# Context attention loop: reciprocal root as the row maximum's factor, residual on VectorE, pieces split a slot later, normalisation before the values' copy

**Trace summary.** The page is one execution under the profiler, slowest core; times in us unless marked ns, Lnnn a source line. Parts: engine busy times, 40 slices in busy tenths (PEclk is TensorE's granted clock), DMA queues, the critical chain, the costliest instruction groups (busy, mean ns, idle before and its releaser), DMA issues. The chain is left out here.

```text
span 767.1 us, 18837 instructions
## 1 busy us (share of the span) xinstructions
PE 644.4 (84%) x6069; PEld 548.9 (72%) x6069; DVE 656.8 (86%) x1985; ACT 567.3 (74%) x1495; POOL 516.4 (67%) x608
## 2 busy tenths in 40 slices
PE   3535699999999999998656999999999999974697
PEld 2424588888888888887544888888888888863365
DVE  5989789998989988999668899999999999967577
ACT  6952588888888888888732788888788888883532
POOL 2672677777777777777634777777777777764323
PEclk9655999999999999999867899999999999996889
DMA  9401010011111111101020000000000000000000
GB/s 317 138 0 35 22 29 29 29 30 29 29 30 29 35 31 29 30 29 30 15 3 14 9 8 8 9 13 11 9 9 9 9 8 9 12 6 29 0 29 28
DMA packets 36480, 22.55 MB, mean 29 GB/s; under 512 B 10912, under 2 KB 34592, under 8 KB 36128
## 3 DMA queue, kind: packets, MB, share of 16 engines
q1 hardware_dynamic: 36384, 21.35, 9.6%
HBM read 20.29 MB, written 1.05 MB: 28 GB/s over the span
## 5 line engine op out<-in xcount | busy, mean ns | idle before, releaser
L1667 DVE SCALAR_TENSOR_TENSOR rope_b<-ps,w_xkv,const 64x256 f32<-64x256 f32 x256 | 123.8, 483 | 8.2
L1764 POOL TENSOR_TENSOR qkT<-rope_a,qkT 128x512 f16<-128x512 f32 x64 | 74.1, 1158 | 55.2 <-ACT qkT L1585 55.2
L1476 PE MATMUL ps<-hT,w_fqkv 128*128 128x256 f16 x768 | 98.1, 279 | 2.8 <-DVE hT L247 1.5
L1056 ACT ACTIVATE prob<-prob,exp_bias,small 128x192 f32<-128x192 f32 (+1 forms) x128 | 75.6, 592 | 21.9 <-DVE exp_bias L1214 21.8
L1757 POOL TENSOR_TENSOR rope_a<-rope_a,rope_b 128x512 f32<-128x512 f32 x64 | 81.7, 1276 | 13.6 <-DVE rope_b L1667 13.6
L1476 PEld LDWEIGHTS ps<-hT,w_fqkv 128*128 128x128 f16 x768 | 76.9, 100 | 13.4 <-DVE hT L247 1.9
L942 PE MATMUL ps<-probT,vpair 128*128 128x128 f16 (+1 forms) x768 | 64.2, 234 | 5.7 <-DVE oT L1232 5.7
L942 PEld LDWEIGHTS ps<-probT,vpair 128*128 128x128 f16 x768 | 56.3, 98 | 10.0 <-issue 6.3
L1592 ACT ACTIVATE prob<-prob,neg_max 128x128 f32<-128x128 f32 (+1 forms) x128 | 56.7, 443 | 9.1 <-DVE neg_max L1678 9.1
L1663 DVE SCALAR_TENSOR_TENSOR rope_a<-ps,w_xkv,const 128x256 f32<-128x256 f32 x128 | 61.3, 479 | 1.7 <-PE ps L1476 1.6
L1360 POOL TENSOR_TENSOR w_fqkv<-xn,w_fqkv 128x256 f16<-128x256 f32 x48 | 32.2, 671 | 43.9 <-ACT w_fqkv L1081 39.3
(11 more groups left out here) (228 smaller groups left out, 1888.2 us busy)
## 6 DMA issues: line engine op xcount, KB each, us to landing
w_fo<-in_L_xattn_wq SPq DMA_DIRECT2D x2, 1024.0 KB, 9.2
w_fo<-in_L_xattn_wo SPq DMA_DIRECT2D x2, 1024.0 KB, 5.7
piece<-in_L_ffn_wq SPq DMA_DIRECT2D x16, 128.0 KB, 2.2
piece<-in_L_ffn_wk SPq DMA_DIRECT2D x16, 128.0 KB, 2.2
piece<-in_L_ffn_wv SPq DMA_DIRECT2D x16, 128.0 KB, 2.2
piece<-in_L_ffn_wo SPq DMA_DIRECT2D x16, 128.0 KB, 2.1
piece<-in_L_ffn_we SPq DMA_DIRECT2D x32, 64.0 KB, 1.9
x<-in_x SPq DMA_DIRECT2D x2, 512.0 KB, 5.7
```

Of the source, the lines that this page charges most:

```text
L1056: nc.scalar.activation(m.prob[:, j % 2, a0:a1], m.prob[:, j % 2, a0:a1], ACT.Exp, bias=m.exp_bias[:, j % 2, t:t + 1], scale=rq[:, j, t:t + 1],
L1476: last = nc.tensor.matmul(bank(j % 2, 256 * i, 256 * i + 256), m.w_fqkv[:, w, c, i, bass.ds(h * HD, HD)], hT[:, a, c, bass.ds(b * S, S)], ...
L1667: nc.vector.scalar_tensor_tensor(out=rope_b[to, j % 2, cols], in0=bank(j % 2)[of, cols], scalar=bias[of, i, h:h + 1], in1=sinT[of], op0=AL ...
L1764: nc.gpsimd.tensor_tensor(m.qkT[:, j % 2, 1], rope_a[:, j % 2], m.qkT[:, j % 2, 0], ALU.subtract).then_inc(s["qlo"], 1)
```

**Old kernel.**

| | before |
|---|---|
| median of 3 runs | 770.75 us (767.78 to 770.77) |
| profiled execution, its own time | 768.89 us |
| profiled execution, span | 767.1 us |
| TensorE matmul busy | 644.4 us (84%) |
| VectorE busy | 656.8 us (86%) |
| ScalarE busy | 567.3 us (74%) |
| GpSimd busy | 516.4 us (67%) |

**Task.**

```python
x = x + _L0_xattn_ref(_layernorm(x), ctx_2048, ctx_2048)
x = x + _L0_ffn_ref(_layernorm(x), ...)
x = x + _L1_xattn_ref(_layernorm(x), ctx_2048, ...)   # the context loop
x = x + _L1_ffn_ref(_layernorm(x), ...)

def _L1_xattn_ref(x, h_ctx_kv, wq, wk, wv, wo, wk_ctx, wv_ctx, q_norm_w, k_norm_w):
    # 16 heads, 4 key/value heads, 128 features each
    q, k, v = x @ wq, x @ wk, x @ wv
    q = rms_norm(q, q_norm_w); k = rms_norm(k, k_norm_w)      # x * rsqrt(mean(x*x) + eps) * w
    k_ctx = rms_norm(h_ctx_kv @ wk_ctx, k_norm_w); v_ctx = h_ctx_kv @ wv_ctx
    q = q * cos + rotate_half(q) * sin
    k = k * cos + rotate_half(k) * sin
    k_full, v_full = concat([k_ctx, k]), concat([v_ctx, v])    # repeated for 4 heads each
    scores = einsum('blhd,bmhd->bhlm', q, k_full) * scale + mask
    probs = softmax(scores)
    out = einsum('bhlm,bmhd->blhd', probs, v_full)
    return out.reshape(B, L, 16 * 128) @ wo
```

**Patch.** The row maximum's operation multiplies scores by rq and takes a minimum, with tables of negated sign, so that it writes negated scaled scores and their minimum; the exponential then has the constant scale -1 and the minimum as its bias, and the operation that made exp_bias is gone. The mask is negated, and the next stage builds its own. The residual is one VectorE operation that reads PSUM, in slot 2, and the ScalarE copy and GpSimd addition are gone. GpSimd splits each piece one slot later; the high halves of pieces 0 and 1 are made on GpSimd, of pieces 2 and 3 on ScalarE, both in slot 1. On ScalarE the normalisation comes before the copy of the values in slot 0.

```diff
--- before.py
+++ after.py
...
@@ -806,8 +803,8 @@
     squares = [m.h[:].rearrange("p t d -> p (t d)")[:, 512 * i:512 * i + 512] for i in range(2)]
     s_stats = sem("x1_stats_next")
     s_nw, s_tab, s_pre, s_turned = sem("x1_nw"), sem("x1_tab"), sem("x1_pre"), sem("x1_turned_tables")
-    K = ("q", "sq", "rq0", "rq", "ra", "rb", "rope", "qT", "qhi", "qlo", "score", "max", "bias", "exp", "inv", "norm", "sqs",
-         "pT", "phi", "plo", "o", "ohi", "olo", "wo", "wo_out", "x",
+    K = ("q", "sq", "rq0", "rq", "ra", "rb", "rope", "qT", "qhi", "qlo", "score", "max", "exp", "inv", "norm", "sqs",
+         "pT", "phi", "plo", "o", "ohi", "olo", "wo", "x",
          "k", "v", "ksq", "rk0", "rk", "ka", "kb", "krope", "vhi", "vlo", "kT", "khi", "klo",
          "load0", "load1", "load2", "load3", "wfull", "whi", "whi_pool", "wlo")
     s = {k: sem("x1_" + k) for k in K}
...
@@ -949,7 +946,7 @@
                 pe.wait_ge(s["olo"], k + 1)
                 pe.wait_ge(s["ohi"], k + 1)
                 if j == 0:
-                    done(pe, s["wo_out"], n)
+                    done(pe, s["x"], n)
                 for t in range(2):
                     for i, (a, w) in enumerate(PASSES):
                         last = nc.tensor.matmul(bank(5, 256 * t, 256 * t + 256),
...
@@ -1050,11 +1047,11 @@
 
             def exponent(n, j):
                 k = 4 * n + j
-                act.wait_ge(s["bias"], k + 1)
+                act.wait_ge(s["max"], 2 * k + 2)
                 done(act, s["inv"], k - 1)
                 for t, (a0, a1) in enumerate(halves_of_scores):
                     nc.scalar.activation(m.prob[:, j % 2, a0:a1], m.prob[:, j % 2, a0:a1], ACT.Exp,
-                                         bias=m.exp_bias[:, j % 2, t:t + 1], scale=rq[:, j, t:t + 1],
+                                         bias=m.neg_max[:, j % 2, t:t + 1], scale=-1.0,
                                          accum_out=m.row_sum[:, j % 2, t:t + 1]).then_inc(s["exp"], 1)
 
             def prob_norm(n, j):
...
@@ -1085,12 +1082,6 @@
                 act.wait_ge(s["o"], k + 1)
                 done(act, s["wo"], k - 1)
                 nc.scalar.activation(m.oT[:, j % 2, 0], ps_o, ACT.Copy).then_inc(s["ohi"], 1)
-
-            def group_out(n):
-
-                act.wait_ge(s["wo"], 4 * n + 4)
-                act.wait_ge(s["x"], n + 1)
-                nc.scalar.activation(group_sum, bank(5), ACT.Copy, scale=1.0 / WS).then_inc(s["wo_out"], 1)
 
             def slots(n):
                 more, beyond = n + 1 < N, n + 2 < N
...
@@ -1102,15 +1093,11 @@
                         q_hi(n, 1)
                     if j == 2 and more:
                         q_hi(n + 1, 0)
-                    if j == 2 and n >= 1:
-                        group_out(n - 1)
                     if j == 3 and beyond:
                         k_squares(n + 2)
                     prob_hi(n, j)
                     if more or j < 3:
                         exponent((k + 1) // 4, (k + 1) % 4)
-                    if j == 0 and more:
-                        v_hi(n + 1)
                     if j == 1 and more:
                         k_hi(n + 1)
                     if j == 2 and more:
...
@@ -1119,8 +1106,11 @@
                         q_squares(n + 2, 0)
                     if more or j < 3:
                         prob_norm((k + 1) // 4, (k + 1) % 4)
-                    if j % 2:
-                        piece_hi(n, j)
+                    if j == 0 and more:
+                        v_hi(n + 1)
+                    if j == 1:
+                        piece_hi(n, 2)
+                        piece_hi(n, 3)
 
             m.ln_hi(act, ln, 0, 2)
             nc.scalar.preload_act_table(ACT.Exp)
...
@@ -1138,7 +1128,6 @@
                 slots(n)
             out_hi(N - 1, 2)
             out_hi(N - 1, 3)
-            group_out(N - 1)
 
 
         @block.vector
...
@@ -1188,7 +1177,7 @@
             def q_sum(n, jp):
                 kp = 2 * n + jp
                 dve.wait_ge(s["sq"], kp + 1)
-                done(dve, s["exp"], 4 * kp - 4)
+                done(dve, s["max"], 4 * kp - 4)
                 sums = rq[:, 2 * jp:2 * jp + 2].rearrange("p h t -> p t h")
                 nc.vector.tensor_reduce(sums, squares[jp].rearrange("p (t h d) -> p t h d", t=2, h=2), AX.X,
                                         ALU.add).then_inc(s["sqs"], 1)
...
@@ -1204,15 +1193,13 @@
                 k = 4 * n + j
                 dve.wait_ge(s["score"], k + 1)
                 done(dve, s["pT"], k - 1)
+                done(dve, s["exp"], 2 * k - 2)
+                dve.wait_ge(s["rq"], 2 * n + j // 2 + 1)
                 nc.vector.memset(m.max_gate[:], 0.0)
                 for t, (a0, a1) in enumerate(halves_of_scores):
-                    nc.vector.tensor_tensor_reduce(m.prob[:, j % 2, a0:a1], bank(2, a0, a1), m.mask[:, a0:a1], 1.0, -3e38,
-                                                   ALU.add, ALU.max,
+                    nc.vector.tensor_tensor_reduce(m.prob[:, j % 2, a0:a1], bank(2, a0, a1), m.mask[:, a0:a1],
+                                                   rq[:, j, t:t + 1], 3e38, ALU.add, ALU.min,
                                                    m.neg_max[:, j % 2, t:t + 1]).then_inc(s["max"], 1)
-                dve.wait_ge(s["max"], 2 * k + 2)
-                dve.wait_ge(s["rq"], 2 * n + j // 2 + 1)
-                nc.vector.scalar_tensor_tensor(out=m.exp_bias[:, j % 2], in0=m.neg_max[:, j % 2], scalar=-1.0,
-                                               in1=rq[:, j], op0=ALU.mult, op1=ALU.mult).then_inc(s["bias"], 1)
 
             def row_inv(n, j):
                 k = 4 * n + j
...
@@ -1231,6 +1218,13 @@
                 dve.wait_ge(s["ohi"], k + 1)
                 nc.vector.tensor_tensor(m.oT[:, j % 2, 1], ps_o, m.oT[:, j % 2, 0],
                                         ALU.subtract).then_inc(s["olo"], 1)
+
+            def residual(n):
+                dve.wait_ge(s["wo"], 4 * n + 4)
+                done(dve, s["x"], n)
+                rows = x[:, bass.ds(n // G * 2, 2), :].rearrange("p t d -> p (t d)")
+                nc.vector.scalar_tensor_tensor(out=rows, in0=bank(5), scalar=1.0 / WS, in1=rows, op0=ALU.mult,
+                                               op1=ALU.add).then_inc(s["x"], 1)
 
             def slots(n):
                 more, beyond = n + 1 < N, n + 2 < N
...
@@ -1244,6 +1238,8 @@
                         q_lo(n, 1)
                     if j == 1 and more:
                         v_lo(n + 1)
+                    if j == 2 and n >= 1:
+                        residual(n - 1)
                     if j == 2 and more:
                         q_lo(n + 1, 0)
                     if j == 3 and more:
...
@@ -1268,12 +1264,12 @@
             dve.wait_ge(s_nw, 32)
             cos = m.cst("cos").rearrange("p (t d) -> p t d", t=2)
             sin = m.cst("sin").rearrange("p (t d) -> p t d", t=2)
-            for dst, w, tab, f in ((m.tab_cos[:, :, 0], 0, cos, HD ** -0.5), (m.tab_cos[:, :, 1], 0, cos, HD ** -0.5),
+            for dst, w, tab, f in ((m.tab_cos[:, :, 0], 0, cos, -HD ** -0.5), (m.tab_cos[:, :, 1], 0, cos, -HD ** -0.5),
                                    (tabk_cos[:, 1:3], 1, cos, 1.0)):
                 gain = norm_w[:, w].unsqueeze(1).broadcast_to([P, 2, HD])
                 nc.vector.scalar_tensor_tensor(out=dst, in0=gain, scalar=f / WS, in1=tab,
                                                op0=ALU.mult, op1=ALU.mult).then_inc(s_tab, 1)
-            for dst, w, f in ((m.tab_sin[:, :, 0], 0, HD ** -0.5), (m.tab_sin[:, :, 1], 0, HD ** -0.5),
+            for dst, w, f in ((m.tab_sin[:, :, 0], 0, -HD ** -0.5), (m.tab_sin[:, :, 1], 0, -HD ** -0.5),
                               (tabk_sin[:, 1:3], 1, 1.0)):
                 for t in range(2):
                     gain = norm_w[:, w].rearrange("p (a d) -> p a d", a=2)[:, ::-1, :]
...
@@ -1300,7 +1296,8 @@
             out_lo(N - 1, 2)
             out_lo(N - 1, 3)
 
-            dve.wait_ge(s["x"], N - G + 1)
+            residual(N - 1)
+            dve.wait_ge(s["x"], N - G)
             m.ln_row_stats(m.x, EARLY, s_stats)
 
 
...
@@ -1353,15 +1343,16 @@
                     hi, lo = (m.w_fo[:, hl, n] for hl in range(2))
                 done(pool, s["wlo"], k)
                 nc.gpsimd.tensor_tensor(full, w, scale, ALU.mult).then_inc(s["wfull"], 1)
-                if j % 2 == 0:
+                if j < 2:
                     nc.gpsimd.tensor_tensor(hi, w, scale, ALU.mult).then_inc(s["whi_pool"], 1)
                 pool.wait_ge(s["wfull"], k + 1)
-                pool.wait_ge(s["whi" if j % 2 else "whi_pool"], 2 * n + j // 2 + 1)
+                pool.wait_ge(s["whi_pool" if j < 2 else "whi"], 2 * n + j % 2 + 1)
                 nc.gpsimd.tensor_tensor(lo, full, hi, ALU.subtract).then_inc(s["wlo"], 1)
 
             def slots(n):
                 more, beyond = n + 1 < N, n + 2 < N
                 for j in range(4):
+                    k = 4 * n + j
```

(22 more changed lines are left out.)

**Predicted.** The prediction took TensorE to set the context loop's pace, with only its idle time to be won. Its terms, 8 + 5 + 4 + 1 = 18 us off 770.75, gave 753 us, range 744 to 763.

**After the run.** New time over old: 0.9654, so faster.

| | before | after |
|---|---|---|
| median | 769.92 us | 743.21 us (741.31 to 744.04) |
| ratio to before | | 0.9654, 95% interval 0.9625 to 0.9683 |
| profiled execution, span | 767.1 us | 741.2 us |
| busy TensorE, VectorE | 644.4, 656.8 us | 636.3, 639.0 us |
| busy ScalarE, GpSimd | 567.3, 516.4 us | 550.7, 500.2 us |

The 769.92 us are the median of four runs; the three shown ahead of the prediction gave 770.75 us. The kernel is 26.7 us (3.5%) faster, a little more than the range of the prediction allowed (744 us at the least). The group's length is the distance between the starts of GpSimd's rope sum of slot 3: 121.59 to 346.45 us over twelve groups before, 120.04 to 325.25 us after.

What follows compares the result with a forecast made beforehand.

Steps and rivals of the forecast that it cites:

- The bound: Context loop: TensorE sets the pace, busy 54.66 of 60 us, so at most about a tenth can be won.
- exp_bias and the order of ScalarE: Chain from score to normalisation: removing exp_bias and normalising before the values' copy saves 8 us plus 5 us.
- TensorE's wait for the normalisation: Before the turn of the probabilities: 8.4 us of TensorE idle, most of it to go, counted as 8 us.
- smaller waits: TensorE's waits for VectorE, perhaps 9 us: about 5 us to go, since VectorE reaches its key rows earlier.
- The residual against the rope products: Third slot, ahead of the query rope: residual about cancels removed exp_bias, so only about 4 of 13.1 us go.
- The end of the stage: Stage end: one operation replaces ScalarE's and GpSimd's 591 and 1266 ns, saving about 1 us.
- The way to the slower side: Maximum waits for reciprocal root, VectorE carries residual: 0.4 us lost per 64 slots, about 778 us; slower by over 0.5%: 0.03.

**Why the prediction was wrong by its size.**

The direction was right, and it was 9.8 us too careful: 753 us forecast, 743.21 us measured.

- **The bound.** The prediction said that TensorE sets the pace of the loop and that its idle times can be struck off one by one, each with a part of the change. Before the change most of them were symptoms of a closed chain through the engines that looked less busy. GpSimd's rope sum held VectorE's exp_bias until it ended (254.04 and 254.07 us in the trace), that held ScalarE's exponential and, behind it, the high half of a weight piece, and GpSimd waited for that half (34.8 us for one piece, 17.4 for the other, between 130 and 380 us) with all its queue up to the next rope sum behind it. The main cause of the measured outcome is that the removal of exp_bias opened this chain. Built up in one order, the change goes like this: the kernel before took 769.92 us; with the new order of ScalarE alone 767.4; with exp_bias removed as well 748.14, which is 19.3 of the 26.7 us, and there GpSimd waits again for VectorE before its rope sum (2.2 us in all between 130 and 330 us, none in the kernel before); with the residual on VectorE as well 742.36; with the pieces moved as well, the kernel after, 743.21. The group went from 18.74 to 17.10 us, and TensorE is busy 58.24 of 60 us.
- **That it was a chain and not exp_bias alone** is shown with exp_bias kept. In the kernel before with the new order (767.4 us), the residual taken from GpSimd and ScalarE gave 758.15 us, and ScalarE's high halves made earlier in their slots, with no work taken away, gave 761.09 us; a closed chain had been expected to give about 758 and about 760. In the kernel after, the residual put back left 742.08 us, no loss.
- **exp_bias and the order of ScalarE, put at 13 us together.** This term was mis-sized: 8 us for TensorE's wait for the normalisation and 5 for smaller waits. The two together took the kernel from 769.92 to 748.14 us, 21.8 us, as exp_bias also stood in the chain that made the rope sum late. An operation of the kind of exp_bias put back in the kernel after cost only 8.0 us (751.17 us): there GpSimd no longer waits for ScalarE's high halves, so the chain does not close, and the exponential stayed cheap. Removing exp_bias also made the exponential cheaper, 501 ns instead of 592 on average, as its factor is a constant; the prediction had no term for this, and how much of the 19.3 us it is worth was not measured.
- **The wait for the normalisation** in slot 1 hangs on the copy of the values. With only this copy put back ahead of the normalisation, the kernel after took 754.0 us, 10.8 more, and slot 1 was again 5.07 us long, not 4.25. The copy waits 0.96 us for an attention product and then takes about 0.9 us. In the kernel before the same edit gave about 2 us: slot 1 fell by 0.60 us and slot 3 grew by 0.54, as the closed chain kept the length of the group.
- **The wait in slot 0** (4.66 us before, 4.25 after) hangs on exp_bias: it stayed at 4.66 in the three kernels that kept exp_bias and changed other parts, and the operation put back in the kernel after made it 4.48. That is 0.41 us per group, 6.6 us in 16 groups, where the prediction had 5 us of smaller waits.
- **Why 566 ns for two elements.** exp_bias stretched to the end of GpSimd's rope sum or of its addition for the keys when it began beside one, up to 1.22 us, ending 0.01 to 0.03 us after it. The Trainium skill, in SBUF — State Buffer, Who interferes with whom, says that a VectorE instruction with two SBUF inputs contends with a GpSimd instruction that reads SBUF, that the sharing is an exclusive lock, and that the order of issue decides who blocks. The trace agrees for these two additions. It does not for GpSimd's power operation of four columns, 1.02 us long, which reads SBUF too: exp_bias, begun 0.37 us after it, took 0.16 us and ended while it still ran. There the measurement decides, with the reserve that spans on GpSimd are rough.
- **The residual against the rope products.** This step failed outright: it held that 0.68 us of residual on VectorE about cancels the removed exp_bias ahead of the rope products, so that only 4 of 13.1 us of TensorE's wait would go. With the residual off VectorE the products ended 5.12 us after the slot's start, with it 5.15 us, since without it VectorE only waits there for ScalarE's exponential. The wait fell by 5.8 us, to 7.3, and slot 3 by 0.41 us per group, 6.6 us in 16 groups.
- **Reading the size.** Rows of matmuls understate a stall. Slot 1 showed 0.60 us idle before the matmul but was 0.82 us longer than without the wait; slot 3 showed 0.86 us, and its stall was about 1.06 us, of which 0.65 is left (both estimates, from the distances between operations in the other slots). By lengths of slots the parts that went were 0.82, 0.41 and 0.41 us, times 16 about 26 us; from matmul rows the prediction had 17. The two traces put most of the gain where the slots do: from the first rope sum to the last the kernel after is 24.0 us shorter, from there to the last output projection 3.9 us shorter (23.5 and 19.6 us; no run took this part by itself), the end 0.7 us longer and the way to the first rope sum 1.2 us longer, together the 26 us between the spans.
- **The pieces.** Moving them was worth nothing by itself in the kernel after (742.36 us with the old slots). It and the residual stand in for each other: with both put back 748.14 us.
- **The end of the stage, put at 1 us saved.** From the start of the last output projection to the next stage's first transpose it took 7.36 us before (388.68 to 396.04) and 8.05 after (361.94 to 369.99). The last residual now stands ahead of VectorE's 2.05 us of row statistics, which before ran while ScalarE and GpSimd worked on it.
- **The way to the slower side** (a maximum made dearer and waiting for the root) was real in kind and small: 62 ns per operation and 1.6 us of waiting for the root in all. VectorE was idle ahead of the row maximum for 14.2 us besides, in which the profile shows no wait; that this took up the 62 ns was not tested.

What stays open: removing exp_bias alone from the kernel before, with the old order, was not run, nor was the cheaper exponential alone. What a part is worth depends on the parts beside it (15.8 or 19.3 us for exp_bias, 9.3 or 5.8 or nothing for the residual), so the steps above hold for the order in which they are told.

**What to carry to other kernels.**

In a software pipeline over several engines, look for the engine that never waits before an operation that others wait for, however low its busy share, and follow it round until the chain closes; shortening a wait outside such a chain gave little here (about 2 us) until it was open, and then 10.8 us. Take what a stall costs from the distance between the same operation in successive slots, against a slot with the same work and no wait. A tiny operation whose mean is several times its minimum can be a sign of another engine's operation. A part of a change put back tells its worth only in the company of the rest: build the change up part by part as well as taking it apart, since one part cost 8.0 us when put back and had gained 15.8 to 19.3 us.

**What was unexpected of the hardware.**

A VectorE operation on two elements per row from SBUF lasted 0.16 us or up to 1.22 us, ending 0.01 to 0.03 us after the GpSimd addition that it met; its mean of 566 ns stood in the trace before and what it said of the waiting was not used in the sum. Beside GpSimd's power operation of four columns it was not held, in the kernel before:

```profile
248.38 1.02 POOL L1321 TENSOR_TENSOR small<-small,neg_half 128x4 f32<-128x4 f32 x1
...
248.75 0.16 DVE L1214 SCALAR_TENSOR_TENSOR exp_bias<-neg_max,small 128x2 f32<-128x2 f32 x1
```

The row maximum with the root as a factor per row, one of its inputs in PSUM, was not held either: 0.55 us for 320 columns while the rope sum ran. It is dearer than the maximum with a constant factor, 481 against 419 ns. The exponential is cheaper with a constant factor, 455 against 544 ns for 192 columns and 547 against 639 ns for 320.
